# A mixture-of-experts layer on TensorE: the halves of the experts' two products run in pairs, one instruction of each in turn

## The diff under test

The order of the halves is new: from the third step on, each half of `w2` is followed by a half of `w1` two steps later, and both are done by `pair`, which issues their matmuls in turn; the two halves of `s2` stand between them, four pairs apart. A half's high part is released for ScalarE by a semaphore of its own (`w_hi_used`), ahead of its low part. The turned product is no longer written to a bank of its own and added by VectorE: a matmul with an identity (`add_low`) accumulates it into the bank of the high product, and one VectorE reduction adds the two column groups. `combine` uses banks 4 and 5 and comes at the first halves; the shared part uses banks 6 and 7 alone; stacking tasks of the adapters move to other halves.

```diff
-ROUND = [("s1", 0), ("w1", 0)] + [x for k in range(1, STEPS) for x in (("w1", k), ("w2", k - 1))]\
-    + [("s2", 0), ("w2", STEPS - 1)]
-HALVES = [(kind, k, x) for kind, k in ROUND for x in range(2)]
-HALVES = [HALVES[0]] + HALVES[2:4] + [HALVES[1]] + HALVES[4:]
+HALVES = [("s1", 0, 0), ("w1", 0, 0), ("w1", 0, 1), ("s1", 0, 1), ("w1", 1, 0), ("w1", 1, 1)]
+for p in range(2 * STEPS - 4):
+    if p in (4, 8):
+        HALVES.append(("s2", 0, p // 4 - 1))
+    HALVES += [("w2", p // 2, p % 2), ("w1", p // 2 + 2, p % 2)]
+HALVES += [("w2", k, x) for k in (STEPS - 2, STEPS - 1) for x in range(2)]
 NHALF = len(HALVES)
 assert NHALF % RAW == 0 and NHALF % SPLIT == 0
-FIRST_HALF = {(kind, k): n for n, (kind, k, x) in enumerate(HALVES) if x == 0}
-COMBINE = 9
+AT = {half: n for n, half in enumerate(HALVES)}
+
+
+PAIRED = [n for n in range(1, NHALF) if HALVES[n][0] == "w1" and HALVES[n - 1][0] == "w2"]
+
+
+W1_AT = [(k, x, AT["w1", k, x]) for k in range(STEPS) for x in range(2)]
+COPY_AT = {(k, x): n + 2 for k, x, n in W1_AT}
+SUM_AT = {(k, x): 4 if k == 0 else n + 2 for k, x, n in W1_AT}
+GELU_AT = {(k, x): 5 if k == 0 else n + (4 - x if k == STEPS - 1 else 5) for k, x, n in W1_AT}
+COMBINE = 1
+SHID_AT = (8, 12)
+GA_AT, WUB_AT = 19, 26
 COMB_BANKS = (2, 3, 4, 5)
 GROUP = E // 2 * SLOTS
-XS_AT = 32
+XS_AT = 34
...
+        a_r = sb("a_r", [SLOTS, TOK], F32R)
+        ident_r = sb("ident_r", [SLOTS, SLOTS], F32R)
         late = sb("late", [P, 6480])
         late_part = part_of(late)
         fN = late_part(0, [NT, D])
         shid = late_part(0, [4, TOK])
-        hid = late_part(1024, [4, SLOTS])
-        hid_q = hid.rearrange("p (b j) s -> p b j s", b=2)
-        a_sb = late_part(1344, [HALF], rows=SLOTS)
+        hid = [late_part(1024 + 4 * SLOTS * b, [4, SLOTS]) for b in range(2)]
+        hid_q = [h_.rearrange("p (b j) s -> p b j s", b=2) for h_ in hid]
...
 # ScalarE, half(e, n)
-                act.wait_ge(w_used, at + 1)
+                act.wait_ge(w_hi_used, at + 1)
+                if not isinstance(e, int) or at >= SPLIT:
+                    act.wait_ge(w_lo_done, at + 1 - SPLIT)
...
-                for k in range(STEPS):
-                    first = FIRST_HALF["w1", k]
-                    if n == first + 3:
-                        act.wait_ge(w_used, NHALF * e + first + 2 + SPLIT)
-                        nc.scalar.activation(a_sb, ps[0:SLOTS, 2, :], ACT.Copy).then_inc(a_copied, 1)
-                        act.wait_ge(hid_ready, STEPS * e + k + 1)
-                        nc.scalar.activation(hid_q, two_parts[:, :, :, 0, :], ACT.Copy).then_inc(part_copied, 1)
-                    if n == first + (6 if k else 4):
+                for k, x, w1_at in W1_AT:
+                    if n == COPY_AT[k, x]:
+                        act.wait_ge(w_used, NHALF * e + w1_at + 1 + SPLIT)
+                        act.wait_ge(a_turned, 2 * (STEPS * e + k) + x + 1)
+                        nc.scalar.activation(a_r[:, :], ps[0:SLOTS, 2 + x, 0:TOK], ACT.Copy).then_inc(a_copied, 1)
+                for k, x, w1_at in W1_AT:
+                    if n == GELU_AT[k, x]:
                         if k == 0:
                             act.wait_ge(b1e_ready, e + 1)
-                        act.wait_ge(turned_added, STEPS * e + k + 2)
-                        for j in range(4):
-                            last = nc.scalar.activation(hid[:, j, :], hid[:, j, :], ACT.Gelu,
+                        act.wait_ge(parts_added, 2 * (STEPS * e + k) + x + 3)
+                        for j in range(2 * x, 2 * x + 2):
+                            last = nc.scalar.activation(hid[k % 2][:, j, :], hid[k % 2][:, j, :], ACT.Gelu,
                                                         bias=b1_e[:, 4 * k + j:4 * k + j + 1])
-                        last.then_inc(gelu_done, 1)
+                        if x == 1:
+                            last.then_inc(gelu_done, 1)
+                    if n == GELU_AT[k, x] and x == 1:
                         act.wait_ge(gelu_done, STEPS * e + k + 2)
-                        nc.scalar.activation(hid_s[0][:, k % 2, :, :], hid, ACT.Copy).then_inc(hid_hi_done, 1)
+                        nc.scalar.activation(hid_s[0][:, k % 2, :, :], hid[k % 2], ACT.Copy).then_inc(hid_hi_done, 1)
...
 # VectorE: add_expert, add_shared, half(e, n)
-                    nc.vector.scalar_tensor_tensor(out=to, in0=ps[:, 6 + r % 2, :], scalar=tok_w_e[:, r // 2:r // 2 + 1],
+                    nc.vector.scalar_tensor_tensor(out=to, in0=ps[:, 4 + r % 2, :], scalar=tok_w_e[:, r // 2:r // 2 + 1],
...
             def half(e, n):
 
                 at = NHALF * e + n
+                dve.wait_ge(w_used, at + 1)
...
-                    if n == FIRST_HALF["w1", k] + 3:
-                        dve.wait_ge(part_copied, STEPS * e + k + 1)
-                        nc.vector.tensor_tensor(hid_q, hid_q, two_parts[:, :, :, 1, :], ALU.add).then_inc(parts_added, 1)
-                    if n == FIRST_HALF["w1", k] + (4 if k else 3):
-                        dve.wait_ge(a_turned, STEPS * e + k + 1)
-                        dve.wait_ge(parts_added, STEPS * e + k + 2)
-                        nc.vector.tensor_tensor(hid, hid, turned, ALU.add).then_inc(turned_added, 1)
-                    if n == FIRST_HALF["w1", k] + (6 if k else 4):
+                    if n == GELU_AT[k, 1]:
                         dve.wait_ge(hid_hi_done, STEPS * e + k + 1)
-                        nc.vector.tensor_tensor(hid_s[1][:, k % 2, :, :], hid, hid_s[0][:, k % 2, :, :].bitcast(F32),
+                        nc.vector.tensor_tensor(hid_s[1][:, k % 2, :, :], hid[k % 2], hid_s[0][:, k % 2, :, :].bitcast(F32),
                                                 ALU.subtract).then_inc(hid_ready, 1)
-                if n in (29, 31):
+                for k, x, w1_at in W1_AT:
+                    if n == SUM_AT[k, x]:
+                        dve.wait_ge(hid_ready, STEPS * e + max(k, 1))
+                        dve.wait_ge(a_turned, 2 * (STEPS * e + k) + x + 2)
+                        nc.vector.tensor_reduce(hid_q[k % 2][:, x], two_parts[:, x].rearrange("p j h s -> p j s h"), X, ALU.add)\
+                            .then_inc(parts_added, 1)
...
-                if n == COMBINE + 2:
+                for x in range(2):
+                    if n == AT["s2", 0, x] + 2:
+                        add_shared(e, x)
+                if n == COMBINE + 3:
                     add_expert(e, (0, 1))
                 if n == COMBINE + 5:
                     add_expert(e, (2, 3))
...
 # TensorE
-            def combine(e, rows, banks=(6, 7, 6, 7)):
+            def combine(e, rows, banks=(4, 5, 4, 5)):
...
-            def turn_lows(e, q):
-
-                pe.wait_ge(a_copied, STEPS * e + q + 1)
-                pe.wait_ge(turned_added, STEPS * e + q + 1)
-                for j in range(4):
-                    last = turn(turned[:, j, :], a_sb[:, j * P:(j + 1) * P], ident[0:SLOTS, 0:SLOTS])
-                last.then_inc(a_turned, 1)
+            def add_low(e, q, x, j):
+
+                if j == 0:
+                    pe.wait_ge(a_copied, 2 * (STEPS * e + q) + x + 1)
+                last = mm(two_parts[:, x, j, 0, :], a_r[:, j * P:(j + 1) * P], ident_r[:, :], start=False, stop=True,
+                          skip_group_check=True)
+                if j == 1:
+                    last.then_inc(a_turned, 1)
+
+            def add_lows(e, q, x):
+
+                for j in range(2):
+                    add_low(e, q, x, j)
+
+            def high(e, n, i):
+
+                kind, k, x = HALVES[n]
+                j, c = i // NC, i % NC
+                return mm(two_parts[:, x, j].rearrange("p h s -> p (h s)"),
+                          half_view(w_s[0][:, n % SPLIT, :], n)[:, c, j * P:(j + 1) * P],
+                          xs_hl[:, c].rearrange("p h s -> p (h s)"), start=(i == 0), stop=(i == 2 * NC - 1), skip_group_check=True)
+
+            def low(e, n, c):
+
+                kind, k, x = HALVES[n]
+                return mm(ps[0:SLOTS, 2 + x, 0:TOK], xs_hl[:, c, 0, :], half_view(w_s[1][:, n % SPLIT, :], n)[:, c, :],
+                          start=(c == 0), stop=(c == NC - 1))
+
+            def output(e, n, j, part, weight):
+
+                kind, k, x = HALVES[n]
+                return mm(ps[0:SLOTS, 4 + x, :], hid_s[part][:, k % 2, j, :],
+                          half_view(w_s[weight][:, n % SPLIT, :], n)[:, j, :],
+                          start=(k == 0 and j == 0 and part == 0 and weight == 0), stop=False)
+
+            def pair(e, n):
+
+                k2, x = HALVES[n - 1][1:]
+                k = HALVES[n][1]
+                if x == 0:
+                    pe.wait_ge(hid_hi_done, STEPS * e + k2 + 1)
+                if k2 == 0 and x == 0:
+                    pe.wait_ge(comb_added, 4 * e + 4)
+                pe.wait_ge(w_hi_done, NHALF * e + n)
+                for j in range(2):
+                    output(e, n - 1, j, 0, 0)
```

(193 more changed lines are left out.)

1 line of the change is left out of this document (removed).

## The computation

```python
h = gelu(jnp.einsum('ecd,edf->ecf', buf, w1) + b1[:, None, :])      # 80 x 1024 by 1024 x 4096
y = jnp.einsum('ecf,efd->ecd', h, w2) + b2[:, None, :]              # 80 x 4096 by 4096 x 1024
a = jnp.einsum('ecr,erd->ecd', gelu(jnp.einsum('ecd,edr->ecr', buf, wd)), wu)
y = y + a
tok = y[e, jnp.minimum(pos_c, cap - 1)]
out = out + tok * keep[:, None].astype(x.dtype) * w[:, None]
...
sh = gelu(xt @ sw1 + sb1) @ sw2 + sb2
sh = sh + gelu(xt @ swd) @ swu
out = out + 0.2 * sh
```

## Where the time went without the edit

| what | value |
|---|---|
| median of 3 runs (lowest to highest) | 1201.11 us (1200.96 to 1202.03) |
| the profiled execution: its own time, its span | 1201.32 us, 1199.4 us |
| TensorE matmul busy, weight loads busy | 1172.6 us (98%), 938.5 us (78%) |
| VectorE busy, ScalarE busy | 927.8 us (77%), 815.7 us (68%) |
| moved by DMA, mean rate over the span | 332.17 MB, 277 GB/s |
| share of the chain that ended last | PE 80%, DVE 11%, issue 4%, ACT 4% |

### Profiler output for the unedited kernel

How to read it: one execution, slowest core, us unless ns; L and a number is a source line. 1 busy time by engine, 2 the same in 40 slices (tenths; PEclk the granted TensorE clock), 3 DMA queues, 4 the chain that set the end, 5 groups by cost and what they waited for, 6 DMA issues and landing times.

```text
span 1199.4 us, 19915 instructions
## 1 busy us (share of the span) xinstructions
PE 1172.6 (98%) x7494; PEld 938.5 (78%) x7494; DVE 927.8 (77%) x936; ACT 815.7 (68%) x1009; POOL 2.2 (0%) x8
## 2 busy tenths in 40 slices
PE   7999999998999999999999999999999999999998
PEld 5448477777978887898879887887887897879876
DVE  4203344457899889979997998799789979997997
ACT  2110333345989688859877886889688868977894
POOL 0000000000000000000000000000000000000000
PEclk9999999999999999999999999999999999999999
DMA  8406000063799999999998999899999999999991
GB/s 315 201 1 256 25 1 1 1 211 94 267 356 379 323 310 367 373 298 340 363 368 281 362 375 352 289 355 379 321 313 363 373 298 337 371 360 300 359 375 67
DMA packets 239858, 332.17 MB, mean 277 GB/s; under 512 B 15755, under 2 KB 165598, under 8 KB 239056
## 3 DMA queue, kind: packets, MB, share of 16 engines
q1 hardware_dynamic: 239824, 331.70, 81.6%
HBM read 330.63 MB, written 1.05 MB: 277 GB/s over the span
## 4 chain that ended last, share of the span: by engine, by line
PE 80%; DVE 11%; issue 4%; ACT 4%; DVEq 0%; DMA 0%; SPq 0%; ACTq 0%
PE ps L1339 15%; PE ps L1327 12%; PE ps L1332 8%; PE ps L1343 8%; PE ps L1373 7%; PE ps L1354 7%; DVE w_lo L869 6%; PE ps L1239 4%; PE ps L1130 2%; PE ps L1101 2%; ACT w_hi L526 2%; PE ps L1209 1%; DVE x_sb L862 1%; PE ps L1301 1%; PE ps L1177 1%
## 5 line engine op out<-in xcount | busy, mean ns | idle before, releaser
L869 DVE TENSOR_TENSOR w_lo<-raw,w_hi 128x2048 fp32r<-128x2048 f32 x288 | 655.3, 2287 | 73.4 <-ACT w_hi L526 71.8
L526 ACT ACTIVATE w_hi<-raw 128x2048 fp32r<-128x2048 f32 x288 | 549.5, 1914 | 139.9 <-PE ps L1343 64.0
L1327 PE MATMUL ps<-xs_hl,w_hi 128*128 128x160 f32 x2048 | 321.9, 255 | 0.0
L1327 PEld LDWEIGHTS ps<-xs_hl,w_hi 128*128 128x128 f32 x2048 | 315.9, 188 | 5.2
L1332 PE MATMUL ps<-w_lo,xs_hl 128*80 128x256 f32 x1024 | 289.7, 283 | 2.5 <-DVE w_lo L869 2.5
L1332 PEld LDWEIGHTS ps<-w_lo,xs_hl 128*80 128x80 f32 x1024 | 154.7, 151 | 8.5 <-DVE w_lo L869 5.3
L1339 PE MATMUL ps<-w_hi,hid_hi 128*80 128x512 f32 x512 | 141.0, 396 | 0.0
L1343 PE MATMUL ps<-w_lo,hid_hi 128*80 128x512 f32 x512 | 138.6, 392 | 0.0
L1339 PE MATMUL ps<-w_hi,hid_lo 128*80 128x512 f32 x512 | 138.3, 391 | 0.0
L1339 PEld LDWEIGHTS ps<-w_hi,hid_lo 128*80 128x80 f32 x512 | 75.3, 148 | 42.4 <-DVE hid_lo L885 1.6
L1343 PEld LDWEIGHTS ps<-w_lo,hid_hi 128*80 128x80 f32 x512 | 75.6, 148 | 42.1
(11 more groups left out here) (255 smaller groups left out, 1304.3 us busy)
## 6 DMA issues: line engine op xcount, KB each, us to landing
raw<-in_L_ffn_w_dram SPq DMA_DIRECT2D x256, 1024.0 KB, 6.6
raw<-in_L_ffn_sw_dram SPq DMA_DIRECT2D x32, 1024.0 KB, 7.4
ring<-in_L_attn_Wout_dram SPq DMA_DIRECT2D x4, 2048.0 KB, 14.9
ring<-in_ctx_dram SPq DMA_DIRECT2D x2, 2048.0 KB, 9.0
ring<-in_L_attn_Wkvb_dram SPq DMA_DIRECT2D x1, 4096.0 KB, 24.5
ring<-in_L_attn_Wqb_dram SPq DMA_DIRECT2D x1, 3072.0 KB, 17.9
late<-in_L_ffn_wu_dram SPq DMA_DIRECT2D x24, 128.0 KB
arena<-in_L_attn_Wkva_dram SPq DMA_DIRECT2D x1, 1280.0 KB, 15.6
```

Source lines behind the costliest of these rows:

```text
L526: nc.scalar.activation(w_s[0][:, n % SPLIT, :], raw[:, n % RAW, :], ACT.Copy).then_inc(w_hi_done, 1)
L869: nc.vector.tensor_tensor(w_s[1][:, n % SPLIT, :], raw[:, n % RAW, :], w_s[0][:, n % SPLIT, :].bitcast(F32), ALU.subtract).then_inc(w_lo_d ...
L1327: last = mm(two_parts[:, x, j].rearrange("p h s -> p (h s)"), hi[:, c, j * P:(j + 1) * P], xs_hl[:, c].rearrange("p h s -> p (h s)"), star ...
```

## A guess before measuring

TensorE was taken as the bound in the expert loop, VectorE close behind; 1201 - 32 (pairs and unpaired halves) + 16 (stall) + 4 (new waits) = 1189 us, stated as 1188, 8 times in 10 between 1168 and 1206.

## Measured

Slower: a run takes 0.68% more time than it did.

The changed kernel takes 1208.92 us (median of 4 runs, 1208.23 to 1209.42), the kernel before 1201.03 us beside it: ratio 1.0068, 95% interval 1.0057 to 1.0080, so 0.7% slower. The profiled execution spans 1206.7 us against 1199.4 us.

A forecast was written before the change was run, and what follows sets the result against it.

The forecast's parts named there:

- The gain of the pairs: TensorE, `w1`/`w2` pairs: 0.2 us saved per pair from hidden weight loads plus 0.1 from the turns, 0.3 us x 12 per expert.
- the 0.1 us for the turns: TensorE, each pair: replacing the turns by two short accumulating matmuls was to save 0.1 us.
- The wait ahead of the first pair: TensorE waits for VectorE's `add_expert` of rows 2 and 3: about 2 us per expert, 16 us in all.
- New waits inside the pairs: ScalarE and VectorE need about 5.0 us per pair against TensorE's 5.0: 0.5 us per expert allowed, 4 us in all.
- The unpaired halves: TensorE, halves outside the pairs: a saving of 0.4 us per expert.
- The strongest way to the other side: VectorE, behind reductions waiting for the next pair's middle, sets 5.5 us per pair: about 1220 us; slower in general had 0.18.

## Review

### Why the prediction was wrong

**Main cause of the outcome.** Pairing saves about 3.5 us per expert on TensorE, and the change gives all of it back. The largest loss is a wait of 1.98 us per expert ahead of the first pair: VectorE's two additions of the expert's output stand in its program behind a reduction that waits for the matmuls just ahead of that pair. At four of the eight waits TensorE's granted clock fell to 1.2 GHz, which cost 1.4 to 1.55 us each; a fifth fall followed two shorter waits for ScalarE in the last expert. With the two additions (and the two small copies that follow them) put ahead of the reduction and nothing else changed, the kernel took 1188.18 us instead of 1208.92, 1.0% less than the 1201 us of before. With the wait kept but filled with matmuls that nobody reads, it took 1200.66 us. By the lengths of the experts in these runs (111.81 us with the wait and no fall, 109.98 with the additions early) the wait itself cost 14.6 us, the four falls at it 6.0 us, and the fifth fall 1.5 us.

**The gain of the pairs: right in size, not in its parts.** I forecast 0.3 us per pair, 3.6 us per expert: 0.2 from weight loads of the short matmuls that go behind long ones, 0.1 from the turns of `w1`'s second product, which are now accumulated by matmuls. A pair takes 5.01 us against 5.305 before, 3.5 us per expert. With the pairs' order and the accumulated turns kept but the matmuls not alternated, most pairs took 5.29 to 5.35 us, as long as before, and the kernel 16 us more than with alternation (the additions stood ahead of the reduction in both). So the alternation carries all of the gain, and the 0.1 us for the turns does not show.

**The wait ahead of the first pair: right in place and size.** I put it at 2 us, found from the order of VectorE's program; measured 1.98 us of idle time, 8 times, or 2.15 us by start times, which is 1.2 us more than forecast over eight experts.

**What waits do to the clock: left out, and the largest error.** I counted the wait as 16 us and stopped there: I had read a granted clock of 0.996 for the kernel before and did not ask what a new wait would do to it. The changed kernel's four runs had 0.987 to 0.990. The four falls at that wait cost another 6.0 us by the lengths of the experts with and without one, the fifth fall, after two other new waits, 1.5 us; the run in which the long wait was filled had no fall in the loop and was 8.3 us faster. Without this term the outcome would have been no change, not slower.

**New waits inside the pairs: mis-sized.** I allowed 0.5 us per expert; they took 1.3 us, 6.6 us more over eight experts. Nearly all of it falls on two pairs of the twelve, the third and the seventh, where the short matmuls wait for ScalarE's high part of the `w1` half: 0.56 and 0.65 us at a time. I had put ScalarE and VectorE at about 5.0 us per pair each, as much as TensorE, but the work is not spread evenly: ahead of that high part ScalarE has 0.60 us more of gelu work in the third pair, and 0.52 us of copies for the adapter in the seventh, and neither in the eleventh, which loses 0.06 us. That these tasks are the cause is read from the timeline; no run moved them.

**The unpaired halves: no gain where I forecast 0.4 us.** What lies outside the pairs and the wait took 48.23 us per expert against 48.26. Against the forecast that is 0.37 us for each of eight experts, 3.0 us. Another 0.7 us was lost in the first expert, which took 112.6 us without a fall: the `combine` matmuls, which the change moved to the first halves, start 0.70 us later in it than in a later expert, after a wait for VectorE of 0.52 us that the other experts do not have.

**The sum.** My terms made 1189 us (I stated 1188), and the measured time lies 19.9 us above that. They left out or mis-sized 7.5 (clock) + 6.6 (waits in pairs) + 3.0 (unpaired) + 1.2 (wait ahead of the first pair) + 0.7 (first expert) + 0.5 (pairs) = 19.5 us. That the kernel with the additions moved took 1188.18 us is not what I forecast for this change: it lacks the wait that my sum contained.

**The strongest way to the other side** that I named, VectorE at 5.5 us per pair, did not come: most pairs ran at 5.01 to 5.02 us. The time came out slower by another way. Its price was also added up wrongly: 0.2 us for each of 96 pairs and 16 us of stall on top of 1201 us make 1236 us, not about 1220.

### What to carry to other kernels

Where two engines work in program order, ask for every new wait which instruction stands ahead of the one waited for and what that one waits for: here VectorE stood still for 2.24 us with 1.40 us of ready work behind the instruction that blocked it, and putting that work ahead of it was worth 21 us, 6 us of them through the clock. Count a stall of TensorE not only by its length: look at the granted clock in the microseconds after it, and compare equal stages with and without a fall. A pairing that hides short matmuls' weight loads behind long matmuls is real time (0.3 us in 5.3 here), but where another engine has extra work in a pair, part of it turns into waits for that engine (1.3 us per expert here).

### What the runs showed of the hardware that was not expected

A wait of 1.97 to 2.01 us on TensorE brought a fall to 1.2 GHz in four experts and none in the other four, in one execution with nearly the same program in each expert; so a stall of that length costs an amount that varies, and two experts compared with each other can mislead. Two waits of 0.59 and 1.11 us close together, in the last expert, were followed by a fall in the changed kernel and in the one with the early additions, and by none in the one with the filled wait. What decides between the two was not tried.
